# Layer-1 attention: the causal mask moves from a TensorE product to a VectorE add in PSUM

### What does this kernel compute?

```python
q = jnp.concatenate([q_c, q_r], axis=-1)
k = jnp.concatenate([k_c, k_r], axis=-1)
scale = 1.0 / D ** 0.5
scores = jnp.einsum('bthd,bshd->bhts', q, k) * scale
causal = jnp.tril(jnp.ones((t, t), dtype=bool))
scores = jnp.where(causal[None, None], scores, jnp.finfo(scores.dtype).min)
probs = jax.nn.softmax(scores, axis=-1)
out = jnp.einsum('bhts,bshd->bthd', probs, v).reshape(b, t, H * D)
return out @ wo
```

### What was edited?

The mask product is left out of `a_scores`. In `a_max`, VectorE first adds the mask to the last 128 columns of the score tile, in place in PSUM, and waits for that add (`a_dm`) before it takes the maximum over the whole tile. The load of `WRR` also moves ahead of that of `WO0` and counts on the semaphore of `CST`; ScalarE's split of `WRR` and VectorE's first use of `CST` both wait for the two loads.

```diff
                 nc.tensor.matmul(o, QH[:, p, tile(tt)], KL[:, p, n0:n1], start=False, stop=False)
-                if n1 == keys:
-
-                    nc.tensor.matmul(o[:, n1 - n0 - P:n1 - n0], IDB[:, :], MASKB[:, :], start=False, stop=False)
                 last = nc.tensor.matmul(o, QL[:, p, tile(tt)], KH[:, p, n0:n1], start=False, stop=True)
...
         def a_max(dve, h, p, i):
             dve.wait_ge(sem("a_s"), 8 * h + i + 1)
+            d = s_view(i)[:, ORDER[i] * P:(ORDER[i] + 1) * P]
+            nc.vector.tensor_tensor(d, d, MASKB[:, :], ALU.add).then_inc(sem("a_dm"), 1)
+            dve.wait_ge(sem("a_dm"), 8 * h + i + 1)
             nc.vector.tensor_reduce(stat(NM, p, i), s_view(i), axis=AX.X, op=ALU.max, negate=True).then_inc(sem("a_m"), 1)
...
             load("cst", CST[:], consts)
+            load("cst", WRR[:], wr.rearrange("(c p) n -> p c n", p=P))
             load("late", WO0[:], wo0.rearrange("(c p) n -> p c n", p=P))
-            load("wr", WRR[:], wr.rearrange("(c p) n -> p c n", p=P))
...
-            act.wait_ge(sem("ld_wr"), 16)
+            act.wait_ge(sem("ld_cst"), 32)
             nc.scalar.copy(WRH[:], WRR[:]).then_inc(sem("wr_hi"), 1)
...
-            dve.wait_ge(sem("ld_cst"), 16)
+            dve.wait_ge(sem("ld_cst"), 32)
             nc.vector.tensor_tensor(wc, WQR[:, :, 0:2 * D].rearrange("p c (n d) -> p c n d", d=D0),
```

### Where does the old version spend its time?

How to read it: one execution, slowest core, us unless ns; L and a number is a source line. 1 busy time by engine, 2 the same in 40 slices (tenths; PEclk the granted TensorE clock), 3 DMA queues, 4 the chain that set the end, 5 groups by cost and what they waited for, 6 DMA issues and landing times.

```text
span 833.3 us, 16763 instructions
## 1 busy us (share of the span) xinstructions
PE 743.7 (89%) x5080; PEld 622.0 (75%) x5080; DVE 623.9 (75%) x1078; ACT 549.0 (66%) x1114; POOL 437.5 (53%) x469
## 2 busy tenths in 40 slices
PE   2927888889878999999989689999999999999898
PEld 1615666666666799989768568888888888889687
DVE  5497999999966987876469857777777777766663
ACT  4445888888716566653616778888888888873450
POOL 5163565656514333422248756677767776745320
PEclk9966999999999999999999989999999999999999
DMA  4006000000009600000000000000000000013001
GB/s 138 1 0 253 1 2 0 0 0 1 1 2 251 166 0 0 0 0 2 0 1 1 0 2 27 14 13 13 25 13 13 25 13 13 13 27 114 1 1 51
DMA packets 9001, 24.96 MB, mean 30 GB/s; under 512 B 3392, under 2 KB 6208, under 8 KB 8256
## 3 DMA queue, kind: packets, MB, share of 16 engines
q1 hardware_dynamic: 8960, 24.45, 9.4%
HBM read 23.33 MB, written 1.11 MB: 29 GB/s over the span
## 4 chain that ended last, share of the span: by engine, by line
PE 71%; DVE 14%; ACT 6%; issue 6%; POOL 2%; DMA 1%; DVEq 0%; ACTq 0%; SPq 0%; POOLq 0%
PE PS L152 9%; PE PS L842 8%; PE PS L153 8%; PE PS L154 8%; PE PS L822 5%; PE PS L859 4%; PE PS L817 4%; PE PS L858 4%; PE PS L818 4%; PE PS L301 3%; DVE AL L378 2%; PE PS L305 2%; PE PS L306 2%; PE PS L564 2%; PE PS L267 1%
## 5 line engine op out<-in xcount | busy, mean ns | idle before, releaser
L1048 DVE TENSOR_TENSOR PTL<-PS,PTH 128x512 fp32r<-128x512 f32 (+1 forms) x160 | 101.3, 636 | 52.7 <-ACT PTH L971 52.2
L1036 DVE TENSOR_REDUCE NM<-PS 128x1 f32<-128x1024 f32 (+7 forms) x128 | 96.3, 753 | 25.5 <-PE PS L822 25.5
L971 ACT CAST PTH<-PS 128x512 fp32r<-128x512 f32 (+1 forms) x160 | 86.6, 543 | 30.8 <-PE PS L842 27.7
L964 ACT ACTIVATE PB<-PS,NM 128x1024 f32<-128x1024 f32 (+7 forms) x128 | 95.2, 745 | 10.3 <-DVE NM L1036 9.9
L353 ACT ACTIVATE AT<-PS 128x512 f32<-128x512 f32 (+1 forms) x160 | 86.4, 591 | 12.8 <-PE PS L267 12.7
L842 PE MATMUL PS<-IDF,PB 128*128 128x128 f32 x576 | 88.1, 276 | 1.3 <-DVE PTL L1048 1.2
L817 PE MATMUL PS<-KH,QH 128*128 128x512 f32 (+1 forms) x192 | 75.5, 393 | 7.9 <-DVE KL L1747 6.9
L858 PE MATMUL PS<-PTH,KVS 128*128 128x256 f32 x320 | 78.8, 282 | 0.0
L352 ACT ACTIVATE AH<-PS 128x512 fp32r<-128x512 f32 (+1 forms) x112 | 65.2, 582 | 16.7 <-PE PS L267 16.7
L822 PE MATMUL PS<-KH,QL 128*128 128x512 f32 (+1 forms) x192 | 76.1, 396 | 0.0
L859 PE MATMUL PS<-PTL,KVS 128*128 128x256 f32 x320 | 75.7, 281 | 0.0
(11 more groups left out here) (298 smaller groups left out, 2220.0 us busy)
## 6 DMA issues: line engine op xcount, KB each, us to landing
LB<-l_rows SPq DMA_DIRECT2D x16, 256.0 KB, 3.5
WO<-in_wo SPq DMA_DIRECT2D x1, 3072.0 KB, 29.5
UP<-in_up SPq DMA_DIRECT2D x1, 2560.0 KB, 8.9
DOWN<-in_down SPq DMA_DIRECT2D x1, 2560.0 KB, 14.6
WQN<-in_wqn SPq DMA_DIRECT2D x1, 1536.0 KB, 6.7
WV<-in_wv SPq DMA_DIRECT2D x1, 1536.0 KB, 14.8
GU<-in_gu SPq DMA_DIRECT2D x1, 1536.0 KB, 6.7
X<-in_x SPq DMA_DIRECT2D x2, 512.0 KB, 4.0
```

Source lines behind the costliest of these rows:

```text
L964: nc.scalar.activation(p_view(i), s_view(i), ACT.Exp, bias=stat(NM, p, i), accum_out=stat(LS, p, i))\
L971: nc.scalar.copy(PTH[:, n % 5, 0:w], PS[:, PT_BANKS[n % 2], 0:w]).then_inc(sem("a_ph"), 1)
L1036: nc.vector.tensor_reduce(stat(NM, p, i), s_view(i), axis=AX.X, op=ALU.max, negate=True).then_inc(sem("a_m"), 1)
L1048: nc.vector.tensor_tensor(PTL[:, slot, 0:w], PS[:, PT_BANKS[n % 2], 0:w], f(PTH[:, slot, 0:w]), ALU.subtract)\
```

### What were the times without the change?

| | before |
|---|---|
| time, median of 3 runs | 836.44 us (835.07 to 836.81) |
| the profiled execution's own time | 834.99 us |
| its span in the profile | 833.3 us |
| busy PE / DVE / ACT / POOL | 743.7 / 623.9 / 549.0 / 437.5 us |
| chain that ended last, by engine | PE 71%, DVE 14%, ACT 6%, issue 6% |

### What happened to the run time?

Slower: a run takes 1.3% more time than it did.

| | after |
|---|---|
| time, median of 4 runs | 847.10 us (845.37 to 847.89) |
| ratio to before (836.11 us, median of 4) | 1.013, 95% interval 1.011 to 1.015 |
| the profiled execution's own time, and its span | 847.89 us, 846.1 us |
| busy PE / DVE / ACT / POOL | 741.2 / 656.5 / 551.4 / 438.2 us |

A forecast was written before the change was run, and what follows sets the result against it. TensorE, busy 33.00 of 33.00 us, was taken to bound layer-1 attention. Of 1.0 us saved a head, chains give back about 0.7; net 0.3 a head, 4.5 us in all: 832 us, range 823 to 844.

The forecast's parts named there:

- TensorE sets the pace, so the product is worth 0.12 us a tile, 15 us in all: Layer-1 attention: dropping the mask product saves TensorE 0.12 us a tile, 8 tiles and 16 heads, 15 us if TensorE stayed full.
- An add costs 0.32 us: On VectorE: each 128-column mask add takes 0.29 us, 0.32 with the handover to the maximum, 2.6 us a head.
- The adds fit into VectorE's idle time in sum: VectorE in a head of layer-1 attention: 12.0 + 2.6 = 14.6 us of at least 15.3 us.
- Two chains, each with 0.4 us of slack, cost TensorE 0.7 of the 1.0 us that it saves in a head: Scores through VectorE and ScalarE to transposes, twice a head: longer chains give back 0.7 of 1.0 us, net 0.3 a head.
- The other side: TensorE waits 1.4 us a head, 843 us: Add costs 0.4 us or more in the chain, TensorE waits about 1.4 us a head for banks: 843 us; slower 0.31.
- The moved load changes nothing: Kernel start: the earlier router load and the later wait on it change nothing after the start.

### Why was the prediction wrong?

It forecast 832 us, a gain of 4.5 us, in a range of 823 to 844; the kernel took 847.1, against 836.1 before. The main cause: in each head, three of the eight adds lengthen one chain that runs from the scores of the first tile through VectorE and ScalarE to the transposes. At the end of that chain TensorE was already waiting before the change; at two points ahead of it, it was some 0.35 us away from waiting. With the adds of the first, third and fifth tile alone the kernel took 845.4 us, a loss of 8.8 against the 836.6 of before in the same round, where the whole change lost 11.0; with the other five alone it took 831.8, a gain of 4.8. Step by step (a group is a set of transposes; a head has ten, in two PSUM banks by turns, and each waits for VectorE's subtraction of the group two before it):

- **TensorE sets the pace, so the product is worth 0.12 us a tile, 15 us in all.** Here the prediction failed first. The 0.12 us were right, as distances on TensorE show. The reason given was that the next weights load behind the mask product; the loads fit it (for the third product 0.03 us ahead of it with the mask product, 594.29 to 594.32, and 0.22 without, 584.33 to 584.55), but no run tests it. With the mask left out altogether the kernel took 827.3 us against 836.6: 9.3 us less, 0.55 us a head and not 0.96. TensorE was busy for 33.00 of 33.00 us and yet waited. Before the change, the transposes of group 1 start 0.75 us after the second product of the half tile ahead of them (587.20 to 587.95); a like half tile, 512 columns with the mask, took 0.58 elsewhere (594.06 to 594.64). The rest, 0.16 us a head on average, is waiting that the profile does not book, since the modelled end of the third product (587.48 and 0.48 us long) covers it:

```profile
587.20 0.40 PE L818 MATMUL PS<-KL,QH 128*128 128x512 f32 x1
```

  What it waited for is the subtraction of group 9: in all six kernels that were profiled, and in every head of theirs, these transposes start 0.15 us after its end. After the change, where the profile does book a wait for it, the distance is the same (end 594.94):

```profile
595.08 0.63 PE L839 MATMUL PS<-IDF,PB 128*128 128x128 f32 x4 [0.40 <-DVE PTL L1048]
```

  Of the 0.41 us a head that the missing mask did not give back, 0.23 lie in the stretch from group 5 to group 1, where this chain ends. The other 0.18 lie between group 1 and group 5 of the next head, and 0.15 of them in a gap ahead of that head's scores.
- **An add costs 0.32 us.** Right: the row of after for all 128 adds has 293 ns, and the maximum starts 0.34 us after the add (584.98 to 585.32).

```profile
L1034 DVE TENSOR_TENSOR PS<-PS,MASKB 128x128 f32<-128x128 f32 x128 | 37.4, 293 | 17.6 <-PE PS L819 17.6
```

  The Trainium skill, "VectorE: DVE Perf Modes", section "The TRN2 errata", gives (N + 151) / 0.96 for a fp32 tensor-tensor add; the estimate for N = 128 is 291 ns, and the trace agrees with its 293.
- **The adds fit into VectorE's idle time in sum.** Right, and beside the point. (The head of 16.2 us in that sum was a little short, the starts show 16.36, and the 15.3 us that were left of it with it.) VectorE was busy for 26.97 of 33.00 us after the change. The five adds off the chain, which kept it busy for 161 of 198 us, made the kernel faster; the three in the chain, at 147 of 198, made it slower.
- **Two chains, each with 0.4 us of slack, cost TensorE 0.7 of the 1.0 us that it saves in a head.** This term was the one that was mis-sized, and it decided the sign. From the kernel without mask to the changed one a head grew from 15.81 to 16.96 us, by 1.15 us; three adds of 0.34 us are 1.0 of it. There are not two chains with a slack each, but one chain in three links, and every link starts where the last one ended late. Rows of before show the slack that was there. VectorE's subtractions (L1048) of groups 8 and 9, and of group 6 in the next head:

```profile
585.44 0.69 DVE L1048 TENSOR_TENSOR PTL<-PS,PTH 128x512 fp32r<-128x512 f32 x1 [0.87 <-ACT PTH L971]
...
587.24 0.56 DVE L1048 TENSOR_TENSOR PTL<-PS,PTH 128x384 fp32r<-128x384 f32 x1 [0.24 <-ACT PTH L971]
...
598.27 0.69 DVE L1048 TENSOR_TENSOR PTL<-PS,PTH 128x512 fp32r<-128x512 f32 x1 [1.17 <-ACT PTH L971]
```

  and TensorE's transposes (L842) that wait for their ends, of groups 9 and 0 together, 1, and 8:

```profile
586.18 0.95 PE L842 MATMUL PS<-IDF,PB 128*128 128x128 f32 x7
...
587.95 0.63 PE L842 MATMUL PS<-IDF,PB 128*128 128x128 f32 x4
...
599.39 0.62 PE L842 MATMUL PS<-IDF,PB 128*128 128x128 f32 x4
```

  Group 6 was subtracted by 598.96, and group 8 transposed from 599.39: 0.43 us later. Group 8 was subtracted by 586.13, and the transposes of group 0 began about 0.33 us into the work of 586.18: some 0.4. Where TensorE waits for such an end after the change, it starts 0.06 us behind it (589.60 to 589.66, 593.27 to 593.33), so some 0.35 us of each was slack. Group 9 was subtracted by 587.80, and group 1 transposed from 587.95: these 0.15 are the handover itself, and there was no slack. The first add uses up most of the first slack. The second and the third meet what is left of the same slack, not a new one, and the last link had none. In the kernel without mask the first two distances, too, were down to 0.10 and 0.06 us on average, so there the chain already set the pace of this stretch, and the three adds are paid in full. The middle link in the timelines of after, from group 6 over the third tile's add, maximum and exponentials to the copy of group 8, each starting as the one before it ends:

```profile
588.91 0.69 DVE L1048 TENSOR_TENSOR PTL<-PS,PTH 128x512 fp32r<-128x512 f32 x1 [1.00 <-ACT PTH L968]
589.52 0.29 DVE L1034 TENSOR_TENSOR PS<-PS,MASKB 128x128 f32<-128x128 f32 x1
589.85 1.09 DVE L1036 TENSOR_REDUCE NM<-PS 128x1 f32<-128x896 f32 x1
...
590.97 1.01 ACT L961 ACTIVATE PB<-PS,NM 128x896 f32<-128x896 f32 x1 [0.37 <-DVE NM L1036]
...
591.97 0.58 ACT L968 CAST PTH<-PS 128x512 fp32r<-128x512 f32 x1
```

  The third link follows on VectorE without a break:

```profile
592.58 0.69 DVE L1048 TENSOR_TENSOR PTL<-PS,PTH 128x512 fp32r<-128x512 f32 x1 [0.65 <-ACT PTH L968]
593.19 0.29 DVE L1034 TENSOR_TENSOR PS<-PS,MASKB 128x128 f32<-128x128 f32 x1
593.51 0.96 DVE L1036 TENSOR_REDUCE NM<-PS 128x1 f32<-128x768 f32 x1
594.39 0.55 DVE L1048 TENSOR_TENSOR PTL<-PS,PTH 128x384 fp32r<-128x384 f32 x1
```

  The add and the maximum of the fifth tile stand between two subtractions in VectorE's order. The transposes of group 1, for which TensorE is waiting, need the second of these. The prediction did not see this link at all, and it is the largest part of the loss: from the start of group 9 to that of group 1 a head took 1.77 us before and 2.51 after.
- **The faster TensorE uses the slack up too.** This was not counted: each product taken out of the stretch brings TensorE 0.12 us sooner to the transposes that then wait.
- **The other side: TensorE waits 1.4 us a head, 843 us.** The outcome was named and its size nearly right. A head takes 16.96 us; 16.36 less the eight products' 0.96 would be 15.40, so TensorE loses about 1.56 us more than before, 0.15 of it in a gap that is no wait for a bank (below). The condition set for it, an add of 0.4 us or more in the chain, was wrong: 0.34 us were enough.
- **The moved load changes nothing.** Right as far as the medians show: with it alone the kernel took 836.63 us against 836.58 (ratio 0.9988 to 1.0017).

What stays open: the two profiled runs differ by more than the medians, by 12.8 us (spans of 833.3 and 846.1). From the first to the last transposes of the attention it is 262.1 us before (488.9 to 751.0) and 271.1 after (492.8 to 763.9), so 9.0 us are the heads. Another 3.9 lie ahead of them, where TensorE's clock rose later (next but one section). How much of the medians' 11.0 us that late start makes was not settled. The gap of 0.15 us a head between the transposes of group 4 and the next scores stands in the kernels that leave the mask product out of the last two tiles of a head, without the mask too (0.51 us from start to start, 0.37 before), and not with the three adds alone (0.36); its cause was not traced.

### What carries over to other kernels?

A TensorE that the profile has busy all the time may still wait, and its busy share does not tell how much its relief is worth. Measure the distance from the end of every other engine's piece to the start of the work that waits for it, take the smallest one along the chain, and compare it with the distance at a wait that is booked: one that is as short, and the same in every head, is no slack. Slack in a chain is shared by all its links, so an operation that is put in at three of them is paid for three times and covered once. Moving work to an engine with idle time helps where that engine waits beside the chain (five adds: a gain of 4.8 us) and harms where others wait for it (three adds: a loss of 8.8), so the idle share decides nothing by itself.

### What did the hardware show beside this?

At the start of the kernel TensorE's granted clock rose from its lower level (1.2 GHz) to the upper one (2.4 GHz) at different times, with the same work of TensorE ahead of it. The products tell it, 0.63 us for 512 columns at the lower and 0.40 at the upper; the clock column of the windows says 1.00 there throughout. Before, the upper level is there by 25.05 us:

```profile
25.05 0.40 PE L152 MATMUL PS<-WQH,XTH 128*128 128x512 f32 x1
```

After, the same product, at 25.73, still runs at the lower one, and the upper is there only by 34.94:

```profile
25.73 0.63 PE L152 MATMUL PS<-WQH,XTH 128*128 128x512 f32 x1
...
34.94 0.40 PE L152 MATMUL PS<-WQH,XTH 128*128 128x512 f32 x1
```

With the moved load alone the change came between the two:

```profile
26.95 0.63 PE L152 MATMUL PS<-WQH,XTH 128*128 128x512 f32 x1
...
29.94 0.40 PE L152 MATMUL PS<-WQH,XTH 128*128 128x512 f32 x1
```

The Trainium skill, "TensorE: Matmul & The Clock Gate", section "What's actually happening", says that the number of matmuls at the lower clock varies from run to run of the same kernel. The rows fit that rule, but they are of different kernels and do not prove it.

The rows also sort with the moved load. In the profiled runs of the three other kernels, with the load in its old place (no mask, three adds, five adds), the first such product at the upper level starts at 24.47 to 24.65 us, as early as before. Both late rises stand in kernels with the moved load, and none of the four early ones does. With one profiled run of each, it stays open whether the load has a part in it; if so, its price does not show in the medians, 836.63 us with the moved load alone against 836.58.
